# Start-up loads in another order, one row spread by TensorE, and four swaps in the last tile of a state-space and router kernel

## The chip, the cores and the metric

The kernel runs as one program on all 8 cores of one Trainium2 chip. Each core computes a quarter-sequence tile pair of the output by itself: there is no exchange between cores. The metric is the device time in microseconds (us) of the slowest core, and what is compared are medians of several executions.

## The reference

The input is x (4 sequences of 512 tokens, 512 wide) and a conditioning vector c (4 x 512). The modulation is `mod = silu(c) @ wmod`, cut into six rows sa, ca, ga, sb, cb, gb. Then:

```
h = layernorm(x) * (1 + ca) + sa
x = x + ga * mixer(h)      # in-projection, causal convolution with 4 taps, silu,
                           # state-space scan with per-head decays from dt,
                           # gating, group RMS norm, out-projection
h = layernorm(x) * (1 + cb) + sb
x = x + gb * ffn(h)        # linear layer plus a top-2 router over 8 low-rank experts
```

The mixer has 128 heads in 8 groups. `dt` is a projection of h, too: `softplus(h @ wdt + bias)`; its running sums inside a chunk give the exponentials of the decays.

## The kernel before

**Work of one core.** A core has 256 tokens of its own and recomputes 256 tokens of prefix, so its layer norm and its projections run over 4 tiles of 128 tokens. The main loop runs over 16 steps T (8 groups, 2 token tiles each, NT = 16). Each engine has its own instruction list, written out by hand and joined by semaphores: an engine executes its list strictly in order, so a wait holds everything behind it. Products run as three fp16 matmuls (high times high, low times high, high times low), and ScalarE makes the high part (`split_hi`, `s_head`, `x_head`, `gT_head`) while VectorE or GpSimd makes the rest (`split_lo`, `scores_rest`, `x_rest`, `gT_rest`).

**The start (each engine's `lead`).** SyncE's queue (SP) issues four loads of x (256 KB each), then `load_wmod(0)` and `load_wmod(1)` (1 MB each, two halves), `nw64`, and two weight pieces of 512 KB. ScalarE's queue issues at the same time, ahead of its own computing: the row of c copied to all 128 partitions (`silu_row <- cr_in.partition_broadcast(P)`, 256 KB written, each time from the same 2 KB), c and three small columns (tiny), the dt weights `wdt_raw` (256 KB) and the convolution's `conv_c` (200 KB). VectorE's list is

```
x_stats(0) .. x_stats(3); x_stats_end(); x_norm()
dtw_low()                    # waits for wdt_ld and for ScalarE's dtw_high
mod_columns(0); mod_columns(1)
mod_scale(); h_full(1); conv_scale(); h_low(0); ...
```

`mod_columns(n)` multiplies four 128x512 slices of a modulation chunk by silu(c) and sums along the row, and `load_wmod(2)` and `load_wmod(3)` wait for it. TensorE transposes the normed x, makes `dt_product` (dt = h @ wdt), then `modulation(2)` and `project(0)`, after which the convolution's taps begin (`tap0` on ScalarE, `tap` on VectorE).

**The end (each engine's `tail`).** It handles steps 14 and 15, then the second layer norm and the expert layer for token tiles 0 and 1. `out_half(15, h)` is half of the last out-projection (12 matmuls of 128x512, fp16), `mixed(i)`, `ffn_stats(i)` and `ffn_norm(i)` are tile i's residual and norm on VectorE, `ffn_transposes(i)`, `ffn_router(i)` and `ffn_base(i)` its fp32 matmuls, `route(i)` the top-2 selection (12 small chained VectorE instructions and one product), `ffn_turn(i)` and `ffn_lora(i)` what needs route's result.

Of the kernel before, what the change touches and what calls it, by code (L numbers as in the profile page):

```python
# [131 lines left out]
def build(nc, x_in, w_in, wdt_in, conv_in, small_in, d_in, nw_in,  # L132
          wb_in, bb_in, wlr_in, lb_in, c_in, cr_in, wmod_in, out):
    with ExitStack() as ctx:
# [76 lines left out]
        def mod_row(m):  # L211
# [3 lines left out]
        silu_row = yin[:, 0, :]  # L215
        gate_tmp = [state[0:1, 1, i * CH:(i + 1) * CH] for i in range(2)]
# [39 lines left out]
        dtw_step, dtps_done, dtp, scan_done, dlast_done, dtT_done, cols_done, dtc_done = (  # L256
            sem(n) for n in ("dtw_step", "dtps_done", "dtp", "scan_done", "dlast_done", "dtT_done", "cols_done", "dtc_done"))
# [131 lines left out]
        def _(sp):  # L389
# [67 lines left out]
            def lead():  # L457
                load_wmod(0)
                load_wmod(1)
                sp.dma_start(nw64[:], nw_in).then_inc(nw_ld, 16)  # L460
                load_piece(PRO_PIECES[0])
                load_piece(PRO_PIECES[1])
                load_wmod(2)
                load_piece(PRO_PIECES[2])
                load_piece(PRO_PIECES[3])
# [47 lines left out]
        def _(pe):  # L513
# [182 lines left out]

            def ln_transposes(k):
# [7 lines left out]
            def dt_product():  # L705

                pe.wait_ge(dtw_step, 2)
                three(sbank[:, :], lambda k: (dtw_hi[:, k, :], dtw_lo[:, k, :], hT_hi[:, k, :], hT_lo[:, k, :]), KT, hlo_done).then_inc(dtps_done, 1)
# [13 lines left out]
            def lead():  # L722
                for k in range(KT):
                    ln_transposes(k)
# [67 lines left out]
            def tail():  # L792
# [27 lines left out]
                ffn_transposes(0)  # L820
                ffn_router(0)
                out_half(NT - 1, 1)
# [14 lines left out]
        def _(act):  # L837
# [193 lines left out]
            def silu_both():  # L1031
                act.wait_ge(cr_ld, 16)
                A(silu_row, silu_row, ACT.Silu).then_inc(silu_step, 1)
                act.wait_ge(c_ld, 16)
                A(silu_c[:], c_sb[:], ACT.Silu).then_inc(silu_step, 1)
# [46 lines left out]
            def lead():  # L1082
                dtw_high()
                dt_a()
                silu_both()
# [64 lines left out]
            act.dma_start(silu_row, cr_in.partition_broadcast(P)).then_inc(cr_ld, 16)  # L1150
            act.dma_start(c_sb[:], c_in).then_inc(c_ld, 16)
            act.dma_start(small[:, 0:3], small_in).then_inc(small_ld, 16)
            act.dma_start(wdt_raw, wdt_in).then_inc(wdt_ld, 16)
            act.dma_start(conv_c[:], conv_in).then_inc(conv_ld, 16)
# [19 lines left out]
            def tail():  # L1174
# [12 lines left out]
                decay(NT - 1, 0)  # L1187
                s_head(NT - 1, 0)
                squares(NT - 2, 1)
                decay(NT - 1, 1)  # L1190
                split_hi(LAST_O[0])
                x_head(NT - 1, 1)
                norm(NT - 2)
                s_head(NT - 1, 1)
# [26 lines left out]
        def _(dve):  # L1221
# [444 lines left out]
            def tail():  # L1666
# [19 lines left out]
                split_lo(dve, V, LAST_O[0])  # L1686
# [276 lines left out]
```

## Time and profile before

| what | value |
|---|---|
| median of 3 runs | 619.66 us (619.08 to 620.73) |
| the profiled execution | 620.49 us |
| its span, slowest core (core 5) | 618.8 us |
| spans of cores 0 to 7 | 614.2, 614.4, 612.4, 614.6, 615.8, 618.8, 615.6, 611.8 us |
| mean granted TensorE clock, cores 0 to 7 | 0.971 to 0.988 |
| busy share on core 5: PE, DVE, ACT, POOL | 89%, 87%, 82%, 56% |

PE is TensorE, DVE VectorE, ACT ScalarE, POOL GpSimd, SPq and ACTq the queues that issue transfers. The span runs from a core's first to its last instruction. The time of an execution is 1.7 us more than the span of its slowest core. The median lies 0.83 us below the profiled execution.

### The profile page before, as it was taken

Reading aid. Unit: us, or ns where it says so; the run is one execution under the profiler, and the core shown is the slowest. Engines: PE = TensorE matmul, PEld = TensorE weight load, DVE = VectorE, ACT = ScalarE, POOL = GpSimd, SP = SyncE. Lnnn points to the kernel's source line nnn. Section 1 sums busy time; section 2 is a strip of 40 time slices with the busy share of each in tenths; the row PEclk is TensorE's granted clock in tenths of the full one; section 3 lists DMA queues with packets and bytes.
Section 4 is the critical chain, followed back from the end, with each engine's and each line's share of the span. In section 5 each row is a group of like instructions: output and inputs, shape, how many; then the busy total and the mean of one; then the engine's idle time right before and its main releaser. Section 6 shows DMA issues by size and latency. Waiting matters only on the chain.

```text
span 618.8 us, 9603 instructions; the slowest of 8 cores (611.8 to 618.8 us)
## 1 busy us (share of the span) xinstructions
PE 551.6 (89%) x3204; PEld 289.7 (47%) x3204; DVE 539.2 (87%) x821; ACT 505.3 (82%) x887; POOL 346.0 (56%) x283
## 2 busy tenths in 40 slices
PE   0497869869999999999999999999999999989876
PEld 0233435435455555555455555554555455545443
DVE  2849986989989898989898989899998989878954
ACT  1487798778979897998989897989798979898821
POOL 1000328556585838583859386756856585868421
PEclk9998979989999999999999999999999999999889
DMA  8957456065343525352445344444344342139000
GB/s 171 289 175 210 117 144 187 34 183 208 119 138 107 177 79 179 109 176 97 138 171 169 104 137 160 146 137 133 131 138 144 106 167 78 60 71 261 29 1 34
DMA packets 24818, 83.72 MB, mean 135 GB/s; under 512 B 3137, under 2 KB 3777, under 8 KB 24642
## 3 DMA queue, kind: packets, MB, share of 16 engines
q1 hardware_dynamic: 23778, 82.25, 42.7%
q10 hardware_dynamic: 992, 0.86, 1.0%
q8 instruction: 26, 0.43, 0.3%
q14 instruction: 22, 0.18, 0.1%
HBM read 82.44 MB, written 0.66 MB: 134 GB/s over the span
## 4 chain that ended last, share of the span: by engine, by line
ACT 31%; DVE 24%; PE 20%; issue 15%; POOL 4%; DMA 3%; SPq 1%; ACTq 0%; DVEq 0%; POOLq 0%
ACT dec L952 9%; DVE z L1234 6%; DVE wo_lo L371 6%; PE bank L522 4%; PE bank L524 4%; PE bank L523 4%; ACT z L876 4%; ACT L960 3%; ACT wo_hi L858 2%; ACT z L891 2%; DMA wo_lo<-in_wmod 2%; ACT dec L960 2%; PE bank L618 2%; ACT wg_hi L858 2%; DVE yin L1272 2%
## 5 line engine op out<-in xcount | busy, mean ns | idle before, releaser
L1234 DVE SCALAR_TENSOR_TENSOR z<-bank,conv_c,z 128x511 f32<-128x511 f32 (+3 forms) x240 | 171.3, 715 | 28.0 <-ACT z L876 25.5
L522 PE MATMUL bank<-hT_hi,wx_hi 128*128 128x512 f16 (+1 forms) x320 | 119.2, 373 | 5.7 <-DVE z L1234 5.4
L523 PE MATMUL bank<-hT_lo,wx_hi 128*128 128x512 f16 (+1 forms) x320 | 118.9, 371 | 0.0
L524 PE MATMUL bank<-hT_hi,wx_lo 128*128 128x512 f16 (+1 forms) x320 | 118.7, 371 | 0.0
L378 POOL TENSOR_TENSOR s_lo<-dec,s_hi 128x1024 f16<-128x1024 f32 x28 | 59.9, 2140 | 99.2 <-ACT s_hi L969 99.2
L876 ACT ACTIVATE z<-bank,conv_c 128x512 f32<-128x512 f32 x80 | 60.0, 750 | 32.2 <-PE bank L524 32.2
L952 ACT ACTIVATE dec<-dec,cols 128x128 f32<-128x128 f32 x256 | 78.3, 391 | 0.0
L1743 POOL TENSOR_TENSOR xdt_lo<-xdt,xdt_hi 128x512 f16<-128x512 f32 x32 | 41.0, 1281 | 34.0 <-ACT xdt_hi L977 34.0
L371 DVE SCALAR_TENSOR_TENSOR wx_lo<-raw,wx_hi 128x1024 f16<-128x1024 f32 x40 | 54.2, 1357 | 0.7 <-ACT wx_hi L858 0.2
L1757 POOL TENSOR_TENSOR g_sb<-xall,dcol 128x512 f32<-128x512 f32 x32 | 54.4, 1700 | 0.0
L371 DVE SCALAR_TENSOR_TENSOR wo_lo<-raw,nw,wo_hi 128x512 f16<-128x512 f32 x64 | 53.2, 881 | 0.9 <-ACT wo_hi L858 0.9
L385 POOL TENSOR_TENSOR g_sb<-g_sb,sg 128x512 f32<-128x512 f32 x28 | 42.1, 1504 | 20.6 <-DVE g_sb L1292 20.6
L522 PE MATMUL bank<-wg_hi,hT_hi 128*128 128x512 f16 x128 | 49.2, 384 | 3.1 <-ACT sg L924 3.0
L522 PEld LDWEIGHTS bank<-hT_hi,wx_hi 128*128 128x128 f16 x320 | 31.5, 98 | 42.1 <-DVE z L1234 8.5
L550 PE MATMUL bank<-ident,z 128*128 128x128 f32 x256 | 38.6, 273 | 12.6 <-DVE xall L1254 8.9
L586 PE MATMUL bank<-wo_hi,gT_hi 128*128 128x512 f16 x128 | 49.5, 387 | 0.2 <-DVE gT_lo L1263 0.2
L587 PE MATMUL bank<-wo_lo,gT_hi 128*128 128x512 f16 x128 | 49.3, 385 | 0.0
L523 PE MATMUL bank<-wg_lo,hT_hi 128*128 128x512 f16 x128 | 49.3, 385 | 0.0
L524 PE MATMUL bank<-wg_hi,hT_lo 128*128 128x512 f16 x128 | 49.2, 384 | 0.0
L588 PE MATMUL bank<-wo_hi,gT_lo 128*128 128x512 f16 x128 | 49.0, 383 | 0.0
L1309 DVE TENSOR_TENSOR dec<-dec,sc 128x1024 f32<-128x1024 f32 x32 | 48.3, 1510 | 0.7 <-ACT dec L960 0.2
L524 PEld LDWEIGHTS bank<-hT_hi,wx_lo 128*128 128x128 f16 x320 | 31.5, 99 | 35.2 <-issue 1.4
(195 smaller groups left out, 1326.7 us busy)
## 6 DMA issues: line engine op xcount, KB each, us to landing
raw<-in_w SPq DMA_DIRECT2D x104, 512.0 KB, 4.7
dec<-cum_dram SPq DMA_DIRECT2D x32, 512.0 KB, 4.7
wo_hi<-in_wmod SPq DMA_DIRECT2D x6, 512.0 KB, 8.1
wo_lo<-in_wmod SPq DMA_DIRECT2D x6, 512.0 KB, 10.6
xall<-in_x SPq DMA_DIRECT2D x4, 256.0 KB, 10.0
wg_hi<-in_wb SPq DMA_DIRECT2D x1, 1024.0 KB, 9.5
z<-gate_dram SPq DMA_DIRECT2D x2, 256.0 KB, 14.2
z<-in_x SPq DMA_DIRECT2D x2, 256.0 KB, 14.2
```

What stands on the lines that cost most here:

```text
L371: ins = V.scalar_tensor_tensor(lo, r, scale, hi, op0=ALU.mult, op1=ALU.subtract)
L378: e.tensor_tensor(s_lo[:, h, :], dec_buf(T, h), s_hi[:, h, :], ALU.subtract).then_inc(slo_done, 1)
L522: mm(out_ap, ah, bh, start=(k == 0), stop=False)
L523: mm(out_ap, ah, bl, start=False, stop=False)
L524: last = mm(out_ap, al, bh, start=False, stop=(k == n_k - 1))
L586: mm(obank[:, :], gT_hi[:, k, :], wo_hi[:, k, :], start=(k == 0), stop=False)
L587: mm(obank[:, :], gT_hi[:, k, :], wo_lo[:, k, :], start=False, stop=False)
L588: r = mm(obank[:, :], gT_lo[:, k, :], wo_hi[:, k, :], start=False, stop=(k == XB - 1))
L876: A(z[:, n % NZ, 0:w], proj[pos % NPB][:, 0:w], ACT.Identity, bias=conv_b(g, j), scale=conv_w(g, j, 3)).then_inc(tap0_done, 1)
L952: r = A(dk, dk, ACT.Relu, bias=minus_cum[:, k:k + 1])
L1234: V.scalar_tensor_tensor(z[:, n % NZ, s:w], proj[pos % NPB][:, 0:w - s], conv_w(g, j, 3 - s), z[:, n % NZ, s:w], op0=ALU.mult, op1=ALU.add ...
L1757: G.tensor_tensor(half(g_sb[:, T % 2, :], h), half(main_x(T // MT, T % MT), h), heads(head_cols(dcol, T // MT, h), HP), ALU.mult).then_inc ...
```

## The change

1. **c.** ScalarE's queue loads c as one row of 2 KB (`c_row`). TensorE spreads it over the partitions with one fp32 matmul against a row of ones (`spread_c`, ahead of the transposes), and ScalarE's silu reads it from that bank. `silu_both` moves ahead of `dtw_high` and `dt_a` on ScalarE.
2. **Loads.** `wdt_raw` and `conv_c` leave ScalarE's queue for SP's, behind `load_wmod(1)` and behind the first weight piece. `nw64` moves behind the third piece. VectorE's list at the start is as it was.
3. **Step 15.** On ScalarE `decay(15,1)` goes ahead of `s_head(15,0)`, and `s_head(15,1)` ahead of `norm(14)`. On VectorE `scores_rest(15,1)` goes ahead of `y_inter(15,1)`, and the first `split_lo` of the last pieces behind `y_all(15,0)`.
4. **Expert layer.** TensorE does `out_half(15,1)` ahead of `ffn_router(0)`. VectorE does `route(0)` after `ffn_norm(1)`.

```
@@ SP lead
                 load_wmod(0)
                 load_wmod(1)
-                sp.dma_start(nw64[:], nw_in).then_inc(nw_ld, 16)
+                sp.dma_start(wdt_raw, wdt_in).then_inc(wdt_ld, 16)
                 load_piece(PRO_PIECES[0])
+                sp.dma_start(conv_c[:], conv_in).then_inc(conv_ld, 16)
                 load_piece(PRO_PIECES[1])
                 load_wmod(2)
                 load_piece(PRO_PIECES[2])
+                sp.dma_start(nw64[:], nw_in).then_inc(nw_ld, 16)
@@ TensorE
+            def spread_c():
+                pe.wait_ge(const_ready, 5)
+                pe.wait_ge(cr_ld, 16)
+                mm(sbank[:, :], ones[0:1, 0:P], c_row, start=True, stop=True).then_inc(crow_done, 1)
@@ dt_product
                 pe.wait_ge(dtw_step, 2)
+                pe.wait_ge(silu_step, 1)
@@ TensorE lead
+                spread_c()
                 for k in range(KT):
                     ln_transposes(k)
@@ TensorE tail
                 ffn_transposes(0)
+                out_half(NT - 1, 1)
                 ffn_router(0)
-                out_half(NT - 1, 1)
                 ffn_base(0)
@@ ScalarE
-                act.wait_ge(cr_ld, 16)
-                A(silu_row, silu_row, ACT.Silu).then_inc(silu_step, 1)
+                act.wait_ge(crow_done, 1)
+                A(silu_row, sbank[:, :], ACT.Silu).then_inc(silu_step, 1)
@@ ScalarE lead
+                silu_both()
                 dtw_high()
                 dt_a()
-                silu_both()
@@ ScalarE queue
-            act.dma_start(silu_row, cr_in.partition_broadcast(P)).then_inc(cr_ld, 16)
+            act.dma_start(c_row, cr_in.rearrange("(o d) -> o d", o=1)).then_inc(cr_ld, 16)
             act.dma_start(c_sb[:], c_in).then_inc(c_ld, 16)
             act.dma_start(small[:, 0:3], small_in).then_inc(small_ld, 16)
-            act.dma_start(wdt_raw, wdt_in).then_inc(wdt_ld, 16)
-            act.dma_start(conv_c[:], conv_in).then_inc(conv_ld, 16)
@@ ScalarE tail
                 decay(NT - 1, 0)
+                decay(NT - 1, 1)
                 s_head(NT - 1, 0)
                 squares(NT - 2, 1)
-                decay(NT - 1, 1)
                 split_hi(LAST_O[0])
                 x_head(NT - 1, 1)
+                s_head(NT - 1, 1)
                 norm(NT - 2)
-                s_head(NT - 1, 1)
@@ VectorE tail
                 y_inter(NT - 1, 0)
-                split_lo(dve, V, LAST_O[0])
+                scores_rest(dve, V, NT - 1, 1)
                 y_inter(NT - 1, 1)
                 y_all(NT - 1, 0)
-                scores_rest(dve, V, NT - 1, 1)
+                split_lo(dve, V, LAST_O[0])
...
                 ffn_norm(0)
-                route(0)
                 mixed(1)
                 ffn_stats(1)
                 ffn_norm(1)
+                route(0)
                 route(1)
```

## Rows read from the trace of the kernel before

**Rows 1.** Span and mean granted clock of a core: core 1.

```profile
core 1: 614.4 us, clock 0.988
```

**Rows 2.** Timeline of core 5, start: start us, us, engine, line, operation [idle before].

```profile
2.19 0.94 ACTq L1153 DMA_DIRECT2D sg<-in_wdt  x1
...
9.35 0.58 SPq L460 DMA_DIRECT2D nw<-in_nw  x1
...
13.84 0.63 ACT L1039 ACTIVATE s_hi<-sg 128x512 f16<-128x512 f32 x1 [6.90 <-DMA sg<-in_wdt]
...
17.63 0.68 DVE L1473 SCALAR_TENSOR_TENSOR s_lo<-sg,s_hi 128x512 f16<-128x512 f32 x1
...
22.91 0.69 DVE L1334 SCALAR_TENSOR_TENSOR wo_lo<-wo_lo,yin 128x512 f32<-128x512 f32 x1 [0.92 <-DMA wo_lo<-in_wmod]
...
24.46 0.23 DVE L1481 TENSOR_SCALAR mod_pre<-mod_sb,small 128x8 f32<-128x8 f32 x1
```

**Rows 3.** DMA queues of core 5: us 4.5 to 6, then 0 to 10.1; q10 is ScalarE's.

```profile
q10 hardware_dynamic: 21, 0.04, 109.3%
...
q10 hardware_dynamic: 217, 0.26, 43.6%
```

**Rows 4.** Stage table, core 5: busy us (instructions) per engine, PEclk, DMA share, GB/s.

```profile
12.00:15.00 3.00, 0.00 (x0) 0.00 (x0) 2.01 (x6) 1.14 (x3) 0.26 (x1) 1.00 1.06 392
```

**Rows 5.** Landing of nw64's transfer after its issue: core 5, then core 1.

```profile
DMA to landing us min/median/max: 13.7/13.7/13.7
...
DMA to landing us min/median/max: 12.6/12.6/12.6
```

**Rows 6.** Timeline of core 1, start.

```profile
6.89 0.53 SPq L460 DMA_DIRECT2D nw<-in_nw  x1
...
20.83 0.23 DVE L1481 TENSOR_SCALAR mod_pre<-mod_sb,small 128x8 f32<-128x8 f32 x1
```

**Rows 7.** DMA queue q10 of core 1, us 0 to 6.3.

```profile
q10 hardware_dynamic: 249, 0.26, 21.4%
```

**Rows 8.** Timeline of core 5, first taps.

```profile
34.13 1.28 ACT L1064 ACT_TABLE_LOAD   x1
...
38.07 0.78 ACT L876 ACTIVATE z<-bank,conv_c 128x512 f32<-128x512 f32 x1 [2.01 <-PE bank L524]
```

**Rows 9.** Timeline of core 5, VectorE in step 15.

```profile
572.84 2.44 DVE L371 SCALAR_TENSOR_TENSOR wo_lo<-raw,nw,wo_hi 128x512 f16<-128x512 f32 x2
...
576.40 2.20 DVE L378 TENSOR_TENSOR s_lo<-dec,s_hi 128x1024 f16<-128x1024 f32 x1
```

**Rows 10.** Timeline of core 5, expert layer.

```profile
595.51 0.66 PE L761 MATMUL bank<-ident,xall 128*128 128x128 f32 x4 [1.04 <-DVE xall L1385]
...
596.81 1.88 PE L772 MATMUL bank<-wg_lo,xall 128*128 128x136 f32 x8 [0.64 <-ACT xall L1163]
...
598.73 0.17 DVE L1643 MAX8 rt<-bank 128x8 f32<-128x8 f32 x1 [3.28 <-PE bank L772]
...
601.66 0.29 DVE L1656 TENSOR_TENSOR BT<-bank,rt 128x128 f32<-128x128 f32 x1
...
602.35 0.69 DVE L1369 SCALAR_TENSOR_TENSOR xall<-bank,z 128x512 f32<-128x512 f32 x1 [0.40 <-PE bank L588]
...
605.56 0.55 DVE L1385 TENSOR_SCALAR xall<-xall,mv,lnr 128x512 f32<-128x512 f32 x1 [0.66 <-POOL lnr L1841]
...
608.76 3.60 PE L779 MATMUL bank<-wg_hi,xall 128*128 128x512 f32 x8
...
613.70 1.13 PE L790 MATMUL bank<-wg_lo,BT 128*128 128x512 f32 x2 [0.37 <-ACT BT L1172]
...
615.58 0.69 DVE L1664 TENSOR_TENSOR xall<-xall 128x512 f32<-128x512 f32 x1
```

**Rows 11.** Timeline of core 0, expert layer: first and last step.

```profile
591.39 0.66 PE L761 MATMUL bank<-ident,xall 128*128 128x128 f32 x4 [1.04 <-DVE xall L1385]
...
610.54 0.69 DVE L1664 TENSOR_TENSOR xall<-xall 128x512 f32<-128x512 f32 x1
```

**Rows 12.** Stage table, core 5, second half of the last out-projection.

```profile
598.40:600.60 2.20, 2.20 (x7) 0.76 (x6) 1.59 (x10) 0.30 (x2) 0.00 (x0) 0.50 0.00 0
```

More of the change, by code:

```diff
@@ L459, in lead @@
                 load_wmod(1)
-                sp.dma_start(nw64[:], nw_in).then_inc(nw_ld, 16)
+                sp.dma_start(wdt_raw, wdt_in).then_inc(wdt_ld, 16)
                 load_piece(PRO_PIECES[0])
+                sp.dma_start(conv_c[:], conv_in).then_inc(conv_ld, 16)
                 load_piece(PRO_PIECES[1])
@@ L464, in lead @@
                 load_piece(PRO_PIECES[2])
+                sp.dma_start(nw64[:], nw_in).then_inc(nw_ld, 16)
                 load_piece(PRO_PIECES[3])
@@ L695, in modulation, with spread_c @@
                 r.then_inc(modps_done, 1)
+            def spread_c():
+                pe.wait_ge(const_ready, 5)
+                pe.wait_ge(cr_ld, 16)
+                mm(sbank[:, :], ones[0:1, 0:P], c_row, start=True, stop=True).then_inc(crow_done, 1)
             def ln_transposes(k):
@@ L722, in lead @@
             def lead():
+                spread_c()
                 for k in range(KT):
@@ L820, in tail @@
                 ffn_transposes(0)
+                out_half(NT - 1, 1)
                 ffn_router(0)
-                out_half(NT - 1, 1)
                 ffn_base(0)
@@ L1187, in tail @@
                 decay(NT - 1, 0)
+                decay(NT - 1, 1)
                 s_head(NT - 1, 0)
                 squares(NT - 2, 1)
-                decay(NT - 1, 1)
                 split_hi(LAST_O[0])
                 x_head(NT - 1, 1)
+                s_head(NT - 1, 1)
                 norm(NT - 2)
-                s_head(NT - 1, 1)
                 gate_silu(NT - 1, 0)
@@ L1685, in tail @@
                 y_inter(NT - 1, 0)
-                split_lo(dve, V, LAST_O[0])
+                scores_rest(dve, V, NT - 1, 1)
                 y_inter(NT - 1, 1)
                 y_all(NT - 1, 0)
-                scores_rest(dve, V, NT - 1, 1)
+                split_lo(dve, V, LAST_O[0])
                 gate_product(dve, V, NT - 1, 0)
@@ L1704, in tail @@
                 ffn_norm(0)
-                route(0)
                 mixed(1)
@@ L1708, in tail @@
                 ffn_norm(1)
+                route(0)
                 route(1)
```

16 lines of the change are left out of this document (8 added, 8 removed).

## The prediction, as it was recorded

> **What bounds the kernel now.** I read the spans of all cores first, then the start of several cores in order of time, the DMA queues in short windows, and last the two ends of step 15 and of the expert layer. Three things are to be seen. First, the slowest core sets the time, and core 5 stands 4.4 us behind core 1 [rows 1]. Of these, 3.6 us are there already when the modulation's columns are done: 24.46 against 20.83 us [rows 2, 6]. The middle is alike on both, so a shift at the start goes one for one into the span. Second, VectorE's list at the start decides that moment: norm of x, `dtw_low` at 17.63, eight column products, `mod_pre` [rows 2]. TensorE's dt product, the modulation row and the first projection hang on it. Third, at the very end a chain of small steps runs from the transposes of tile 0 to the last addition, with TensorE and VectorE waiting for each other [rows 10].
>
> **Start, what is taken away.** The copy of c to all partitions is dear for its size. From 4.5 to 6 us its 21 packets fill the 16 DMA engines (109%) [rows 3], so that x can't come in. Up to its landing q10 took 43.6% of 10.1 us, which is 4.4 us of all engines; I take off 0.3 us, an estimate, for the tiny transfers behind it: 4.1 us. On core 1 it is 21.4% of 6.3 us, 1.35, less 0.3: 1.0 us [rows 7]. This explains most of core 5's lag. The 200 KB of conv now come behind the first piece: at the 392 GB/s of the stage from 12 to 15 us this takes 0.5 us out of the way [rows 4].
>
> **Start, what is added.** The dt weights were on ScalarE's queue and landed at 13.84, issued at 2.19; VectorE took them up at 17.63, so they were no wait [rows 2]. They now stand on SP's queue behind 2 MB of modulation, where nw64 stood. But `dtw_low` still stands ahead of the column products in VectorE's list. So behind its wait are queued all eight products, `mod_scale`, `h_full` and `conv_scale`, and for these wait ScalarE's h, the dt product and the loads of wmod 2 and 3. Where do they land? nw64 landed at 9.35 + 13.7 = 23.05 on core 5 and at 6.89 + 12.6 = 19.5 on core 1 [rows 2, 5, 6]. The new place has the same 2 MB and 1 MB of x ahead and the same 256 KB (now its own). So W = 23.05 - 4.1 - 0.5 = 18.4 on core 5 and 19.5 - 1.0 - 0.5 = 18.0 on core 1. From W on: ScalarE's half 0.63 plus a handover, 0.7; then from `dtw_low` to `mod_pre` 24.46 - 17.63 = 6.83, less the 0.92 of waiting for wmod 1, which is there by then: 5.9. Sum W + 6.6: 25.0 on core 5 (before 24.46: +0.5) and 24.6 on core 1 (before 20.83: +3.8). The change makes the cores alike: it hits the early ones and nearly spares the late one. Bounds for W are under the rivals.
>
> **Start, the rest.** `spread_c` is one fp32 product of 512 columns. The two fp32 matmuls that end the kernel take 1.13 us [rows 10]; with a slow clock twice that. TensorE has nothing else before the transposes and silu(c) is wanted only after W: nothing, and no gain either, since the row of c was in time already. Without that cover it would be 1.1 to 2.3 us. The load of conv has two slots of a piece between it and W and is wanted 7 us after W: nothing. nw64 is wanted long after. SP's queue holds no wait until wmod 2. That transfer is issued after the first four column products, so it moves with W, and with it the third piece and wmod 3; the queue is emptier then, so I cost it at nothing. It hides behind dt product and `project(0)`; uncovered it would cost what it is late. Since `dt_a` now comes after silu, the exponential's table is in place when dt needs it, and the load at 34.13 (1.28 us) falls away. But ScalarE then waits 2.01 us for TensorE at the first tap, so the 1.3 us go into that wait [rows 8]: nothing.
>
> By the Trainium skill (ScalarE: Activation LUTs, What ACT_TABLE_LOAD costs) a switch costs about 2.66 us with its drain, where the row shows 1.28 and the next instruction right behind. By the page 0.7 us would be left over beyond the 2.01 of cover, and the sum would be 0.7 us lower.
>
> **Step 15.** The two exponentials used one table before (no second load), so putting them together saves only a place: 1.0 us of ScalarE moves into its wait for VectorE. VectorE's row of work there has no gap from 572.84 on. With the new order it waits for `s_head(15,1)`, 0.5 to 1.1 us, after which the work is the same. Against that, `split_lo` (2.44 for two halves, where two others take 1.40) and `scores_rest` (2.20) ran beside GpSimd and were slowed by about 1 us each [rows 9]; one of them may get out of its way. Between -0.7 and +0.6 us: I take 0.
>
> **Expert layer.** Before, core 0 needs 591.39 to 611.23, 19.8 us, and core 5 595.51 to 616.27, 20.8 us, as TensorE's clock was 0.50 of full speed in the out-projection [rows 10 to 12]. New, from the start of the transposes: 0.66; `out_half(15,1)`, 12 matmuls that need 2.6 us at full clock (an estimate from half the clock's 0.43 us each); VectorE from `mixed(1)` to the end of `ffn_norm(1)`, 602.35 to 606.11, 3.8; `route(0)`, 598.73 to 601.95, 3.2. TensorE uses this time for `ffn_router(0)` and `ffn_base(0)` (1.0 and 3.4), then the transposes of tile 1, and then stands still for 1.4 us: `ffn_turn(0)` waits for `route(0)` and holds `ffn_router(1)`. This is the new wait. Then turn 0.3; router 1.0 (its inputs lie ready; 1.88 when it was fed [rows 10]); base 3.4; first lora 0.9; turn and copy 0.6; last lora 1.1; VectorE 1.45. Sum 19.1 us. Gain 0.7 on core 0 and its like, 1.7 on core 5.
>
> **Sum.** Core 5: 618.8 + 0.5 + 0 - 1.7 = 617.6. Core 1: 614.4 + 3.8 - 0.7 = 617.5. The others come out below. So the slowest span falls by 1.2 us, and I put that on the median: 619.66 - 1.2 = 618.5 us. (The profiled execution was 620.49, 1.69 above its span and 0.83 above the median; in its terms 619.3.) About 0.3%, 1.9 us, is what a measurement of this kernel can tell from no change.
>
> **Rivals.**
> - *The gain at the start is larger.* With the repeated reads gone, all of x comes in sooner. 3.3 MB at 392 GB/s are 8.4 us [rows 4]; from the first issues at 3 us, with 1.5 us to report, 13 us. Half-way between that and 18.4, W = 16. Core 1 then has 615.5, core 5 615.2, and the time is 616.5. For it: the copy's packets plainly stop the others. Against: core 1, hardly troubled by it, had nw64 as late as 19.5 [rows 5, 6]. Chance 0.30.
> - *Slower: the wait for the dt weights is not paid back.* If core 5's late start has another cause and only bytes count, 456 KB less are 1.2 us: W = 21.9 and `mod_pre` at 28.5, +4.0; with -1.7 at the end 621.1 of span, 622.0 us. It decides from W = 21.4 on core 5. For it: nothing in VectorE's order makes way for the late weights. Against: 109% of the DMA engines in that one queue. Chance 0.18.
> - *The low clock stays with the last out-projection.* At 0.50 of the clock [rows 12] its 12 matmuls take 5.2 us, 2.6 more: core 5 at 620.2, 621.1 us; core 0's gain of 0.7 would be a loss of 1.9. For it: TensorE was idle ahead of it, and still is, though for a shorter time. Chance 0.10.
> - *The forecast.* W near 18, tail at 19.1: 618.5, with its own range 616.8 to 620.2. Chance 0.42.
>
> **Numbers.** The range reaches from the larger gain to the edge of the slower case: 616.0 to 621.8. Faster by over 0.3% (below 617.8): all but a little of the first rival and a fifth of the forecast, 0.36. Slower (above 621.5): 0.18. Within: 0.46.
>
> **What will show it.** Right: VectorE stands idle just ahead of L1473's successor for the DMA of sg, on every core, and `mod_pre` comes at 24 to 25 us on all of them, within 1 us; the landing of x on core 5 is 3 us sooner; q10 has hardly any share. TensorE idle about 1.4 us ahead of the turn of tile 0, and 19.1 us from the transposes of tile 0 to the last addition. No table load at dt's exponential, and ScalarE's wait ahead of the first tap longer instead. Wrong: the dt weights landing before the norm of x is done, or after 21 us; low clock in the last product; VectorE's row in step 15 ending more than 1 us away from where it was.

## The result, and the profile after

The changed kernel takes 623.18 us (median), the kernel before, beside it, 619.94; the ratio is 1.0037 with a 95% interval of 1.0020 to 1.0055, so it is slower by 0.37%. The forecast was 618.5 us, with a range of 616.0 to 621.8: wrong in sign, and the time lies outside the range. In the experiments the chip often gave some cores a lower clock for a long part of an execution; such executions are left out of every time below and such cores of every span (what is left is called undisturbed), so some experiments have only spans and moments within the trace.

The first thing to read is the span of each core of the changed kernel:

```profile
core 0: 616.1 us, clock 0.970
...
core 5: 616.0 us, clock 0.967
...
core 7: 621.5 us, clock 0.972
```

The mean of the eight is 617.5 us, where before it was 614.7, and the slowest went from 618.8 to 621.5 (its execution from 620.49 to 623.18). I cut every span at two moments, `mod_pre` and the transposes of tile 0, and took the mean of the eight cores (2.5 us follow the last addition in both kernels):

| mean of 8 cores, us | before | after | difference | slowest core: before (core 5), after (core 7) |
|---|---|---|---|---|
| start to `mod_pre` | 21.97 | 23.39 | +1.4 | 24.46, 24.31 |
| `mod_pre` to the transposes of tile 0 | 569.97 | 570.49 | +0.5 | 571.1, 571.8 |
| transposes of tile 0 to the last addition | 20.17 | 21.08 | +0.9 | 20.76, 22.88 |

The three differences add up to 2.9, and the mean span grew by 2.8. Between the two slowest cores the start is the same (-0.15), the middle brings +0.7 and the end +2.1: together +2.7, which is the whole. These are two different cores. Core 5 itself, on which the forecast was built, fell from 618.8 to 616.0, and core 7 rose from 611.8, the shortest span of all, to 621.5.

**The start** (timeline of core 7 of the changed kernel; columns as in [rows 2]):

```profile
3.28 2.04 PE L703 MATMUL bank<-yin,dec 1*128 1x512 f32 x2 [3.28 <-DMA yin<-in_cr]
3.93 0.69 DVE L1465 BATCH_NORM_STATS2 bn<-xall 128x6 f32<-128x512 f32 x1 [2.73 <-DMA xall<-in_x]
...
17.74 0.63 ACT L1049 ACTIVATE s_hi<-sg 128x512 f16<-128x512 f32 x1 [11.70 <-DMA sg<-in_wdt]
18.39 1.28 ACT L1053 ACT_TABLE_LOAD   x1
18.48 0.69 DVE L1481 SCALAR_TENSOR_TENSOR s_lo<-sg,s_hi 128x512 f16<-128x512 f32 x1 [5.62 <-ACT s_hi L1049]
...
19.68 0.20 ACT L1053 ACTIVATE small<-small 128x1 f32<-128x1 f32 x1
...
24.31 0.23 DVE L1489 TENSOR_SCALAR mod_pre<-mod_sb,small 128x8 f32<-128x8 f32 x1
```

x is there at 3.9 us and `spread_c` (L703) is long over when its result is wanted. Then VectorE stands idle for 5.62 us in front of `dtw_low` (L1481), for ScalarE's half of the dt weights, which landed at 17.7. From there to `mod_pre` it is a fixed row of work: 5.8 us, where [rows 2] had 6.8 with one wait in it.

**The end** (timeline of the same core; TensorE, VectorE and GpSimd):

```profile
596.10 0.66 PE L771 MATMUL bank<-ident,xall 128*128 128x128 f32 x4 [1.04 <-DVE xall L1393]
...
600.11 3.60 PE L789 MATMUL bank<-wg_hi,xall 128*128 128x512 f32 x8
...
603.06 0.17 DVE L1651 MAX8 rt<-bank 128x8 f32<-128x8 f32 x1
...
603.26 1.32 DVE L1652 TENSOR_SCALAR rt<-rt 128x8 f32<-128x8 f32 x1
603.29 1.27 POOL L1854 TENSOR_TENSOR xall<-xall,wg_lo 128x512 f32<-128x512 f32 x1 [0.73 <-DVE xall L1393]
...
603.54 0.60 PE L771 MATMUL bank<-ident,xall 128*128 128x128 f32 x4
...
607.42 0.48 PE L796 MATMUL bank<-ident,BT 128*128 128x128 f32 x1 [3.28 <-DVE BT L1664]
...
607.69 2.02 PE L782 MATMUL bank<-wg_lo,xall 128*128 128x136 f32 x8
...
609.50 5.56 PE L789 MATMUL bank<-wg_hi,xall 128*128 128x512 f32 x8
...
618.29 0.69 DVE L1672 TENSOR_TENSOR xall<-xall 128x512 f32<-128x512 f32 x1
```

L771 are the transposes, L782 `ffn_router`, L789 `ffn_base`, L796 `ffn_turn`. TensorE stands still for 3.28 us ahead of the turn of tile 0 (forecast: 1.4). The router behind it takes 2.02 us, and `ffn_base(1)` 5.56 where `ffn_base(0)`, the same eight products, took 3.60. The stage table of this core tells why (us from:to, length, busy of PE, PEld, DVE, ACT, POOL, then the granted clock, DMA share, GB/s):

```profile
602.00:605.00 3.00, 2.14 (x8) 0.90 (x7) 2.30 (x6) 0.38 (x3) 1.82 (x2) 1.00 0.00 0
605.00:608.00 3.00, 0.58 (x3) 0.58 (x4) 2.05 (x10) 1.31 (x4) 0.00 (x0) 0.77 0.00 0
608.00:611.00 3.00, 3.00 (x10) 2.18 (x10) 1.08 (x7) 0.47 (x3) 0.00 (x0) 0.50 0.00 0
611.00:614.00 3.00, 3.00 (x5) 1.20 (x4) 1.73 (x8) 0.00 (x0) 0.00 (x0) 0.59 0.00 0
614.00:617.00 3.00, 2.63 (x8) 1.01 (x6) 1.00 (x2) 0.28 (x1) 0.00 (x0) 1.00 0.00 0
```

The granted clock is full before the idle stretch and half (1.2 GHz) right behind it, on this core for about 6 us. Five of the eight cores show a drop there: core 7 needs 22.9 us from the transposes to the last addition, the other four 21.3 to 21.6, with some 3 us at half clock. Cores 0, 3 and 4 do not; they need 19.88 us, which is no less than the 19.84 of [rows 11]: even at full clock the new order of the expert layer gains nothing. On these three a drop came earlier, as the stage table of core 0 has it, whose idle stretch is in the second row:

```profile
590.00:593.00 3.00, 3.00 (x9) 1.06 (x7) 2.01 (x5) 0.22 (x1) 0.55 (x1) 0.50 0.03 5
...
602.00:605.00 3.00, 0.03 (x1) 0.04 (x1) 2.53 (x13) 1.69 (x6) 0.10 (x1) 1.00 0.00 0
605.00:608.00 3.00, 3.00 (x14) 2.02 (x15) 1.49 (x9) 0.47 (x3) 0.00 (x0) 1.00 0.00 0
```

**Step 15.** The stretch that holds the change runs from VectorE's second `dec<-dec,sc` of the step to the transposes of tile 0. Before it is 24.4 us on seven of eight cores, as on core 5 (the transposes are at 595.51 in [rows 10]); core 4 has 24.9:

```profile
571.11 1.21 DVE L1309 TENSOR_TENSOR dec<-dec,sc 128x1024 f32<-128x1024 f32 x1
```

After, on core 7, the transposes are at 596.10, 24.7 us behind:

```profile
571.43 1.22 DVE L1317 TENSOR_TENSOR dec<-dec,sc 128x1024 f32<-128x1024 f32 x1
...
573.76 1.98 DVE L379 TENSOR_TENSOR s_lo<-dec,s_hi 128x1024 f16<-128x1024 f32 x1 [0.52 <-ACT s_hi L979]
...
576.86 2.34 DVE L372 SCALAR_TENSOR_TENSOR wo_lo<-raw,nw,wo_hi 128x512 f16<-128x512 f32 x2
```

`s_lo` (L379) now stands ahead of `split_lo` (L372) and waits 0.52 us for ScalarE's `s_hi`; both are only 0.1 to 0.2 us shorter than in [rows 9]. The other cores of the changed kernel have 24.7 (four more), 25.2 (cores 3 and 4) and 26.0 us (core 0). The mean went from 24.4 to 25.0, so the whole +0.5 of the middle lies here. Of it 0.3 us strike every core. Cores 0, 3 and 4 have 0.5 more, with the low clock just ahead of the transposes, as core 4 had before. And on core 0 ScalarE waits for the weights of the last out-projection, where in the kernel before it had the second exponential to do (1.04 us):

```profile
568.09 1.34 ACT L868 ACTIVATE wo_hi<-raw,nw 128x512 f16<-128x512 f32 x2 [1.59 <-DMA raw<-in_w]
```

There VectorE's wait grows from 0.52 to 1.45 us. Four more cores have such a wait of ScalarE, of 0.25 to 1.14 us, but VectorE's stretch is not longer by it.

Between core 5 before and core 7 after this stretch differs by only 0.3; the other 0.4 us of their middle lie ahead of step 15, where the change has nothing.

### The profile page after: what moved, and what is told of

Read it like the earlier page. It is cut to its first block, busy times and chain, and to the rows that moved or that the text cites. A ratio compares the mean times of both kernels' runs of the same rounds, so it can differ in the third digit from the quotient of the medians.

```text
span 621.5 us, 9607 instructions; the slowest of 8 cores (616.0 to 621.5 us)
## 1 busy us (share of the span) xinstructions
PE 553.0 (89%) x3206; PEld 290.4 (47%) x3206; DVE 539.7 (87%) x821; ACT 503.4 (81%) x886; POOL 345.9 (56%) x283
## 4 chain that ended last, share of the span: by engine, by line
ACT 31%; DVE 25%; PE 20%; issue 15%; POOL 4%; DMA 3%; SPq 1%; ACTq 0%; DVEq 0%; POOLq 0%
ACT dec L962 8%; DVE z L1242 6%; DVE wo_lo L372 6%; PE bank L525 4%; PE bank L527 4%; PE bank L526 4%; ACT z L886 4%; ACT L970 3%; ACT wo_hi L868 3%; ACT z L901 2%; ACT dec L970 2%; PE bank L621 2%; DMA sg<-in_wdt 2%; DVE yin L1280 2%; ACT wg_hi L868 2%
## 5 line engine op out<-in xcount | busy, mean ns | idle before, releaser
L379 POOL TENSOR_TENSOR s_lo<-dec,s_hi 128x1024 f16<-128x1024 f32 x28 | 59.9, 2140 | 99.9 <-ACT s_hi L979 99.9
L372 DVE SCALAR_TENSOR_TENSOR wx_lo<-raw,wx_hi 128x1024 f16<-128x1024 f32 x40 | 54.2, 1356 | 0.7 <-ACT wx_hi L868 0.2
L372 DVE SCALAR_TENSOR_TENSOR wo_lo<-raw,nw,wo_hi 128x512 f16<-128x512 f32 x64 | 52.8, 876 | 1.5 <-ACT wo_hi L868 1.5
L386 POOL TENSOR_TENSOR g_sb<-g_sb,sg 128x512 f32<-128x512 f32 x28 | 42.0, 1503 | 20.6 <-DVE g_sb L1300 20.6
L526 PEld LDWEIGHTS bank<-hT_lo,wx_hi 128*128 128x128 f16 x320 | 31.5, 98 | 35.0 <-issue 8.0
```

The lines of the kernel that those rows point to most:

```text
L372: ins = V.scalar_tensor_tensor(lo, r, scale, hi, op0=ALU.mult, op1=ALU.subtract)
L379: e.tensor_tensor(s_lo[:, h, :], dec_buf(T, h), s_hi[:, h, :], ALU.subtract).then_inc(slo_done, 1)
L526: mm(out_ap, ah, bl, start=False, stop=False)
```

## One third of the change at a time

The change has three separate places, so three kernels have one each.

**start_only** is the changed kernel with step 15 and the expert layer in their old order.

> The kernel before with the changes of the start alone (c spread by TensorE, silu first, dt and conv weights behind the modulation). Theory A (the end costs, not the start): mod_pre comes at 22.8 to 24.3 us on all cores as in the changed kernel, rows of step 15 and of the expert layer as before; the slowest core keeps its place, so the time is within 0.3% of before, 618.5 to 620.5 us. Rival B (the start costs): the later columns on the early cores and the new wait for the dt weights show in the slowest core too, 621 to 623 us.

Measured: `mod_pre` at 22.7 to 24.7 us on all cores; x at 3.6 to 4.4. TensorE doesn't wait ahead of the turn of tile 0, and on cores with a full clock the end takes 19.8 us, or 20.8 where the clock was low in the last out-projection, as on core 5 of the kernel before. Cores 6 and 7 have spans of 617.5 and 617.8 us; there is no time to compare, so the expected 618.5 to 620.5 us are not tested. The moments of the start are those of the changed kernel, and neither the wait nor the low clock behind it belongs to the start.

**step15_only** is the kernel before with the new order of step 15.

> The kernel before with the swaps of step 15 alone. Theory A: the second gate silu of step 15 comes 0.3 to 0.6 us later after the first than in the kernel before (6.2 instead of 5.8 us), as VectorE waits for the second s_head and the work that was slowed beside GpSimd is slowed all the same; time +0.1 to +0.7 us. Rival (no effect, what I forecast): interval 5.8 us, time unchanged.

Measured: the gates (ScalarE's two `gate_silu` of step 15) are 5.7 to 7.1 us apart, on six of eight cores over 6. The distance of the gates is a poor measure, though: in the kernel before it is 5.7 us on six cores and 6.2 on two, and the stretch down to the transposes is 24.4 us on both kinds. By that stretch the four cores of this trace with a full clock there have 24.7 us, against 24.4 before. So the new order costs 0.3 us, the lower end of theory A's 0.3 to 0.6, and the forecast of no effect fails by that. The one undisturbed time is 619.4 us, against 617.7 to 619.2 (3) of the kernel before.

**expert_only** is the kernel before with these edits alone:

```
                 ffn_transposes(0)
+                out_half(NT - 1, 1)
                 ffn_router(0)
-                out_half(NT - 1, 1)
...
-                route(0)
                 mixed(1)
                 ffn_stats(1)
                 ffn_norm(1)
+                route(0)
```

> The kernel before with the two swaps of the expert layer alone. Theory A: TensorE stands still about 3.3 us ahead of the first turn; from the transposes of tile 0 to the last addition 20 us on cores at full clock and 22 to 23 us on cores whose clock falls to half after that wait (base product of tile 1 at 5.0 to 5.6 us instead of 3.6); time +1 to +3 us, 621 to 622.5 us. Rival (my forecast): 19.1 us, time 0.7 to 1.7 us below before.

Measured: 620.33 and 621.53 us, against 618.19, 619.15 and 617.74 of the kernel before on the same chip (2 to 3 us more; the first lies below the 621 to 622.5 that was expected). All eight cores have the 3.28 us and a low clock behind them, and need 21.3 to 22.9 us, 1.5 to 3 more than the usual 19.84 of before. The slowest such end (TensorE of core 3 of this kernel; here L786 is the turn, L779 the base):

```profile
602.16 0.47 PE L786 MATMUL bank<-ident,BT 128*128 128x128 f32 x1 [3.28 <-DVE BT L1656]
...
604.24 5.56 PE L779 MATMUL bank<-wg_hi,xall 128*128 128x512 f32 x8
```

So the edit that was to gain 0.7 to 1.7 us loses by itself. Two questions remain: does the wait or the clock behind it cost the time, and why is the wait 3.3 us and not 1.4?

## Is it the wait, or the clock behind it?

**filled_wait** leaves the wait as long as it is and gives TensorE something to do in it:

```
                 ffn_transposes(1)
+                for k in range(13):
+                    mm(proj[2][:, :], gT_hi[:, k % XB, :], wo_hi[:, k % XB, :], start=True, stop=True)
                 ffn_turn(0)
```

> The changed kernel, with 13 matmuls of 128x512 (fp16, into a bank that nobody reads any more, about 2.8 us of work at full clock) between the transposes of tile 1 and ffn_turn(0), where TensorE stood still for 3.28 us. The output is untouched. Theory A (the idle stretch itself lowers the clock of what follows): ffn_base(1) takes 3.6 us on all cores instead of 3.6 to 5.6, router(1) 1.1, and the stretch from the transposes of tile 0 to the last addition is 19.9 us on all cores, as on the three cores that kept their clock. Theory B (the low clock has another cause, such as the heavy step 15 before it): some cores still show 4 to 5.6 us for ffn_base(1) and 21 to 23 us for the stretch.

Measured, TensorE of core 7 (L836 are the products that nobody needs):

```profile
602.63 2.97 PE L836 MATMUL bank<-wo_hi,gT_hi 128*128 128x512 f16 x13
606.07 0.33 PE L796 MATMUL bank<-ident,BT 128*128 128x128 f32 x1 [0.47 <-DVE BT L1666]
606.23 1.10 PE L782 MATMUL bank<-wg_lo,xall 128*128 128x136 f32 x8
607.17 3.60 PE L789 MATMUL bank<-wg_hi,xall 128*128 128x512 f32 x8
```

`ffn_base(1)` takes 3.60 us on all eight cores, and the end 19.88 to 19.94 on all eight. Useless work makes the end up to 3 us shorter. Theory A holds: the idle stretch costs its own length once, and the low clock of what follows a second time.

**router1_first** fills it with work that is needed anyway:

```
                 ffn_transposes(1)
-                ffn_turn(0)
                 ffn_router(1)
+                ffn_turn(0)
                 ffn_base(1)
```

> The changed kernel with TensorE's router product of tile 1 ahead of the turn of tile 0. Theory A (the turn's wait holds the router, and its length lowers the clock): the wait is split in two of 1 to 2 us, the base product of tile 1 starts 0.8 us sooner and its clock stays full on most cores; time 1 to 3 us below the changed kernel, 620 to 621.5 us. Rival (the clock falls for another reason, for instance the time since the last low stretch): only 0.8 us of gain, the long base product stays on as many cores as before, 622 us or more.

Measured on the four undisturbed cores: 19.00, 19.00, 19.01 and 20.52 us. TensorE's wait is split in two, 1.27 us ahead of the router, whose input ScalarE still copies, and 0.55 us ahead of the turn (core 4):

```profile
602.16 1.45 PE L782 MATMUL bank<-wg_lo,xall 128*128 128x136 f32 x8 [1.27 <-ACT xall L1171]
604.17 0.33 PE L796 MATMUL bank<-ident,BT 128*128 128x128 f32 x1 [0.56 <-DVE BT L1664]
...
604.33 3.61 PE L789 MATMUL bank<-wg_hi,xall 128*128 128x512 f32 x8
```

This is the 19.1 us of the forecast, got by an order that the change doesn't have. One core still fell to the low clock (its base took 5.02), so two short waits make the drop rarer and don't exclude it. There is no time to compare, so the expected 620 to 621.5 us are not tested. Over all kernels that have the 3.28 us (the changed one, expert_only, dt_split_later, step15_head_first, dt_back_only) 35 of 40 cores had a slow `ffn_base(1)`. The five that had not, cores 0, 3 and 4 above and two more, all had a low stretch just ahead of the transposes of tile 0. That alone does not protect a core: four of the 35 had one there too, ending somewhat earlier, and fell all the same (core 1 of step15_head_first is one).

## Why the wait is 3.3 us

**bias_later** holds GpSimd's `ffn_bias(1)` back until tile 0's route is done:

```
                 ffn_rstd(1)
+                pool.wait_ge(fhw_done, 1)
                 ffn_bias(1)
```

> The changed kernel, with GpSimd's ffn_bias(1) held back until ffn_norm(1)'s neighbour, the router's copy for tile 0 to fp16 (fhw_done), is done, so that it no longer runs beside route(0)'s second instruction. Theory A (the two share something and the small VectorE instruction waits for GpSimd's 1.27 us): that instruction takes 0.23 instead of 1.32 us, TensorE's wait ahead of ffn_turn(0) shrinks from 3.28 to about 2.2 us, and the stretch from the transposes to the last addition is 1.1 us shorter. Theory B (the 1.32 us are the instruction's own or its wait for the router's result): nothing changes.

Measured (core 0, VectorE, TensorE and GpSimd):

```profile
598.57 0.23 DVE L1652 TENSOR_SCALAR rt<-rt 128x8 f32<-128x8 f32 x1
...
601.64 0.33 PE L796 MATMUL bank<-ident,BT 128*128 128x128 f32 x1 [2.19 <-DVE BT L1664]
601.67 1.27 POOL L1854 TENSOR_TENSOR xall<-xall,wg_lo 128x512 f32<-128x512 f32 x1 [3.80 <-DVE BT L1664]
```

The instruction of 8 columns falls from 1.32 to 0.23 us, the wait from 3.28 to 2.19, and the end is 18.8 us on five of the six cores whose clock was full there; on the sixth it fell behind the wait, and the end took 20.54. Theory A holds: a VectorE instruction of 8 columns that meets GpSimd's 1.27 us over 512 columns lasts until that is over. The one undisturbed time is 619.92 us.

## Step 15 once more

**step15_head_first** tests whether what was queued behind ScalarE's wait for the weights is what is late:

```
-                split_hi(LAST_O[0])
                 x_head(NT - 1, 1)
                 s_head(NT - 1, 1)
+                split_hi(LAST_O[0])
                 norm(NT - 2)
```

> The changed kernel, with one edit in ScalarE's list of step 15: x_head(15,1) and s_head(15,1) stand ahead of split_hi of the last projection's first half. In the changed kernel ScalarE waits there for the DMA of that half's weights (1.59 us on core 0), and VectorE, whose scores_rest(15,1) now comes ahead of its own half of the split, waits 1.45 us for s_head(15,1). Theory A (the exponential that was moved ahead used to fill ScalarE's wait for these weights, and what was queued behind it is now late): VectorE's wait ahead of s_lo goes, and from the first to the second gate of the step it takes 5.3 to 5.8 us instead of 6.2 to 6.6. Theory B (the 0.4 us come from instructions slowed beside GpSimd): still 6.2 to 6.6.

Measured: 5.7 us between the gates on all eight cores, which is the sign that theory A named. But the stretch from the second `dec<-dec,sc` to the transposes is 24.7 us on seven of the eight (25.2 on core 1, with a low clock just ahead of the transposes), as on the undelayed cores of the changed kernel, and not the 24.4 of before. VectorE of core 7 has the same wait as before this edit:

```profile
571.59 1.97 DVE L379 TENSOR_TENSOR s_lo<-dec,s_hi 128x1024 f16<-128x1024 f32 x1 [0.53 <-ACT s_hi L979]
```

So theory A fits what is peculiar to core 0 above, and not the 0.3 us that every core loses. For those the rows leave this: `s_lo` needs ScalarE's `s_hi` (1.06 us) of a product that VectorE has just made, and with the new order one instruction of 0.7 us stands between the two, where before there were 4 us of work. No run moves `scores_rest` alone, so this is argued and not shown. What is shown is that the new order gives nothing here, with either order of ScalarE.

## The start: which half helps, which half costs

**c_spread_only** keeps TensorE's spread of c and silu's new place, and leaves the weights where they were. **weights_moved_only** is the reverse, on the kernel before. The edit that tells the first from the changed start:

```
-                sp.dma_start(wdt_raw, wdt_in).then_inc(wdt_ld, 16)
+                sp.dma_start(nw64[:], nw_in).then_inc(nw_ld, 16)
                 load_piece(PRO_PIECES[0])
-                sp.dma_start(conv_c[:], conv_in).then_inc(conv_ld, 16)
...
             act.dma_start(small[:, 0:3], small_in).then_inc(small_ld, 16)
+            act.dma_start(wdt_raw, wdt_in).then_inc(wdt_ld, 16)
+            act.dma_start(conv_c[:], conv_in).then_inc(conv_ld, 16)
```

> The kernel before, with the spread of c over the partitions by TensorE and silu ahead of the dt weights' split alone: the dt weights and conv stay on ScalarE's queue, and the norm's weights ahead of x. Theory A (the copy of c with its repeated reads was what held x back on the late core): x is there at 3.5 to 5 us on every core, mod_pre at 19 to 21 us on every core, earlier than before (20.4 to 24.5) and than with the whole change (22.8 to 24.3), since the dt weights are there in time. Theory B (the move of the weights is what brought x in sooner): x at 5.7 to 9.3 us as before, mod_pre up to 24 us on some cores.

> The kernel before, with the weights of dt and conv moved to SP's queue behind the modulation and the norm's weights behind them, and c still copied to all partitions by the DMA. Theory A (the copy holds x back): x at 5.5 to 9 us with differences of 2 us or more between cores, the dt weights at 17 to 23 us and mod_pre at 23 to 28 us, later than with the whole change on most cores. Theory B (the move alone brings x in sooner): x at 3.5 to 5 us and mod_pre at 23 to 24.5 us on all cores.

Measured:

| | x there, us | dt weights taken up | `mod_pre`, all cores (mean) | time |
|---|---|---|---|---|
| before | 5.7 to 9.3 | 9.9 to 14.6 | 20.4 to 24.5 (21.97) | 618.0 to 618.9 (5) |
| c_spread_only | 3.5 to 4.3 | 8.4 to 10.3 | 18.6 to 20.6 (19.44) | 615.59 (1) |
| weights_moved_only | 5.8 to 7.8 | 18.1 to 20.9 | 26.0 to 28.8 (27.33) | 623.92, 624.03 |
| the whole change | 3.5 to 4.4 | 16.2 to 17.7 | 22.8 to 24.3 (23.39) | 621.1 to 625.0 |

(The first three times are of one chip; weights_moved_only has a ratio of 1.0086, 1.0062 to 1.0110.) Theory A holds for both: the copy is what held x back, and spreading c by TensorE alone gains 2.5 us on the mean. The move of the weights costs 4.0 us on top of it (2.2 to 5.3, core by core), and 5.4 where the copy stays. The wait vanishes where the weights stay on ScalarE's queue (core 2 of c_spread_only, the latest of its cores): VectorE takes them up at 14.19 with no wait.

```profile
10.26 0.63 ACT L1047 ACTIVATE s_hi<-sg 128x512 f16<-128x512 f32 x1 [4.59 <-DMA sg<-in_wdt]
...
14.19 0.68 DVE L1481 SCALAR_TENSOR_TENSOR s_lo<-sg,s_hi 128x512 f16<-128x512 f32 x1
```

The DMA queues of us 0 to 8 show the copy (core 7 of weights_moved_only, then core 7 of the changed kernel; packets, MB, share of the 16 engines):

```profile
q10 hardware_dynamic: 355, 0.26, 28.5%
xall<-in_x SPq DMA_DIRECT2D x4, 256.0 KB, 8.4
```

```profile
q10 hardware_dynamic: 289, 0.01, 2.1%
xall<-in_x SPq DMA_DIRECT2D x4, 256.0 KB, 4.5
```

The tiles of x land 4.5 us after their issue, where with the copy they need 8.4.

**dt_split_later** keeps the weights' new place and moves the instruction that waits for them:

```
                 x_norm()
-                dtw_low()
                 mod_columns(0)
+                dtw_low()
                 mod_columns(1)
```

> The changed kernel, with VectorE's dtw_low between the first four and the last four column products instead of ahead of all eight. Theory A (at the start the wait for the dt weights stands ahead of work that does not need them): mod_pre comes 2 to 4 us sooner than the 22.8 to 24.3 us of the changed kernel on every core, about 20 to 21 us, and the whole span shortens by as much. Theory B (the modulation's own weights end the wait at that place): mod_pre stays within 1 us of where it was.

Measured: `mod_pre` at 20.1 to 21.9 us, 2.4 us sooner on the mean (20.98 against 23.39). On core 5 VectorE has four products done when it comes to wait for the dt weights, and waits 2.66 us, where it waited 4.40 in the changed kernel:

```profile
12.52 0.69 DVE L1342 SCALAR_TENSOR_TENSOR wo_hi<-wo_hi,yin 128x512 f32<-128x512 f32 x1
...
17.71 0.69 DVE L1481 SCALAR_TENSOR_TENSOR s_lo<-sg,s_hi 128x512 f16<-128x512 f32 x1 [2.66 <-ACT s_hi L1049]
...
21.09 0.23 DVE L1489 TENSOR_SCALAR mod_pre<-mod_sb,small 128x8 f32<-128x8 f32 x1
```

From `mod_pre` to the transposes it is 569.9 us (mean of the four undisturbed cores), as ever: what is gained at the start goes through.

## The parts put together

**dt_back_only** is the whole change, with the edit of c_spread_only.

> The changed kernel with the weights of dt and conv back on ScalarE's queue and the norm's weights back ahead of x; everything else of the change stays. Theory A (the place of these weights alone costs 4 us on every core, and step 15 and the end of the expert layer cost 0.5 and up to 3 us): mod_pre at 18.6 to 20.6 us instead of 22.8 to 24.3, last stretch still 19.9 to 22.9 us, time 617 to 618.5 us, ratio to the kernel before 0.995 to 0.998. Theory B (something else of the change costs more): 620 us or more.

Measured: 618.40, 619.22, 619.63 and 619.79 us; the one undisturbed run of the kernel before beside it has 617.99. `mod_pre` is at 18.4 to 21.1. The slowest core of the trace needs 22.83 us for the end. I expected at most 618.5 by theory A and at least 620 by B, and three of the four times lie between. Against the changed kernel's 623.18 the move of the weights alone accounts for some 3.7 us of time. Against the kernel before, the start is 2.5 us sooner on the mean (19.52), and the rest of the change takes all of it back: the time is set by the worst of eight cores, and seven of eight have the low clock at the end.

**all_mended** has `dtw_low` as in dt_split_later, step 15 in the old order, router1_first and bias_later. **all_mended_head** is the same with step 15 as in step15_head_first.

> The changed kernel with four edits: dtw_low behind the first four column products, step 15 in the old order, ffn_router(1) ahead of ffn_turn(0), and ffn_bias(1) held back. If the parts add up: start 2 to 4 us sooner, step 15 0.4 us shorter, last stretch 18 to 19 us on all cores instead of 19.9 to 22.9. Against the kernel before: slowest core's start 3 us sooner, end 1 to 2 us shorter, so 615 to 616 us against 619.7, ratio 0.993 to 0.995. If only the end is mended and the start is bound by the modulation's weights: 618 us, ratio 0.997.

> The kernel with four edits (dtw_low behind the first four column products, the router of tile 1 ahead of the turn of tile 0, the bias held back, and in place of step 15's old order the new one with s_head(15,1) ahead of split_hi). If step 15 in the new order is only as good as the old one: spans of 610 to 613 us on cores with an undisturbed clock, as before this edit. If the new order with the head first gains: the two gates 5.3 us apart and spans 0.4 us shorter. Against the kernel before 0.988 to 0.993.

Measured: the end is 17.9 us on all sixteen cores, with no wait ahead of the turn, and the spans of undisturbed cores are 609.8 to 612.7 and 609.4 to 613.5 us (before: 611.8 to 618.8). There is one undisturbed time, 614.75, of the second, against 618.0 to 618.9 (5). The two edits of the end add up: 0.9 and 1.1 us off 19.9 make 17.9. The meeting with GpSimd has not gone, it has moved: on core 0 of all_mended `ffn_bias(1)` runs from 601.47 to 602.74 and now meets the same instruction of `route(1)`, which takes 1.17 us and ends at 602.77; there `ffn_base(1)` covers it. From `mod_pre` to the transposes it is 570.2 and 570.5 us, and within it the stretch of step 15 is 24.4 us in the old order and 24.7 in the new one, on cores without late weights or a low clock.

**cheap_start_old15** and **cheap_start_head** have the weights back on ScalarE's queue in place of the moved `dtw_low`.

> The start of dt_back_only, step 15 in the old order, ffn_router(1) ahead of ffn_turn(0), and ffn_bias(1) held back. If the parts add up: mod_pre at 18.6 to 20.6 us, 570 us from there to the transposes of tile 0, 17.9 us to the last addition, 2.5 us to the end: 609 to 611 us of span on the slowest core, 612 us of time, ratio to the kernel before 0.988. If TensorE's clock or the DMA's late pieces take something back: 614 us or more.

> As cheap_start_old15, but with step 15 in the new order and s_head(15,1) ahead of split_hi. The two mended orders of step 15 were within 0.3 us of each other before (570.2 and 570.5 us from mod_pre to the transposes): 612 us again, ratio 0.988. If the new order gains where the weights come in time: up to 0.7 us less, 611.3.

Measured: cheap_start_old15 613.42, 614.34 and 614.36 us; cheap_start_head 614.58, and 616.47 with two cores at a lower clock throughout the end. The kernel before had 617.99 beside them, and 617.7 to 620.2 in the ten undisturbed ones of all experiments. So the first beats both kernels: its median of 614.34 is 0.7% below the 618.5 that is the median of those ten (with a single run of before beside it there is no interval). It is about 2 us above what I expected: its slowest core has 20.19 us to `mod_pre` and 17.92 for the end, as expected, but 572.0 and not 570 in between. One of these 2 us lies in step 15, where ScalarE waits 1.49 us for the last weights (25.3 us instead of 24.4); the other is the difference from core to core.

```profile
core 5: 612.6 us, clock 0.987
```

The end of its core 5 (L780 the router, L794 the turn, L787 the base): nothing stands still ahead of the turn.

```profile
600.90 1.45 PE L780 MATMUL bank<-wg_lo,xall 128*128 128x136 f32 x8 [0.64 <-ACT xall L1171]
602.45 0.33 PE L794 MATMUL bank<-ident,BT 128*128 128x128 f32 x1
602.62 3.61 PE L787 MATMUL bank<-wg_hi,xall 128*128 128x512 f32 x8
```

## Why the prediction was wrong

- **Start: the mechanism held, its sizes did not.** "The change makes the cores alike: it hits the early ones and nearly spares the late one." W, the moment at which the dt weights are taken up, was 16.2 to 17.7 us (forecast 18.0 to 18.4), `mod_pre` 22.8 to 24.3 (24.6 to 25.0), and VectorE was idle in front of `dtw_low` on every core. By core, `mod_pre` moved by -1.6 on core 5 (forecast +0.5) and +2.6 on core 1 (forecast +3.8), which lies between the forecast and its rival of the larger gain. On core 7 it moved by +3.9.
- **The rest of the start held.** `spread_c` took 2.04 us, within the 1.1 to 2.3, and is covered. The load of the table ahead of dt's exponential is gone (on core 5 none lies between 18.2 and 38.1 us), and the saving went into the wait ahead of the first tap, as argued: 3.60 us on core 5 against the 2.01 of [rows 8], and that tap comes 14.0 us after `mod_pre` against 13.6. The 2.66 us of the Trainium skill (ScalarE: Activation LUTs, What ACT_TABLE_LOAD costs) aren't seen: the load at 18.39 above takes 1.28 us and the next instruction stands right behind it at 19.68. The 0.7 us that the page's figure would have left over weren't gained.
- **Step 15: taken as 0 within -0.7 and +0.6.** The order costs 0.3 us on every core, and the mean is +0.5, near the bad end. The forecast saw VectorE's wait for `s_head`, "0.5 to 1.1 us" (0.52 on core 7, 1.45 on core 0), and set against it that one of two slow instructions "may get out of its way". Neither did (1.98 and 2.34 us on core 7). It did not see that late weights of the last out-projection can reach VectorE through ScalarE, as on core 0.
- **Expert layer: the step that failed.** TensorE "then stands still for 1.4 us" was 3.28, and "Sum 19.1 us" was 19.88 at full clock and 21.3 to 22.9 on five of eight cores. There are two errors. The wait: `route(0)`, put down as 3.2 us from [rows 10], took 4.3 (603.06 to 607.37), as its second instruction met GpSimd's `ffn_bias(1)`, which it had not met in the old order; bias_later shows it. The rest of the difference costs no time: 0.6 us are a slip, as the forecast's own terms have TensorE done at 8.3 us (0.66, 2.6, 1.0, 3.4 and 0.6 for the transposes) and `route(0)` at 10.3, which is 2.0 and not 1.4, and 0.2 are TensorE being through sooner. The clock: everything behind the wait was priced at full clock, though [rows 12] show that it can be half in this part, and the rival of the low clock looked for it only at the last out-projection. There the new order did what was hoped: `ffn_base(0)` starts 3.95 to 4.01 us after the transposes on all eight cores, and none has core 5's lost microsecond. The clock fell after the new wait instead. filled_wait shows that cost alone, up to 3 us.
- **The sum, and the core that it rests on.** For the slowest core of each trace the terms of "Core 5: 618.8 + 0.5 + 0 - 1.7" came out as 618.8 - 0.15 + 0.7 + 2.1 = 621.5. The gain of 1.7 was the only term that carried the forecast below no change, and it is the one with the wrong sign. "The others come out below" is the other premise that failed: core 7 came out at 621.5, where 611.8 + 3.9 for its start, 2.8 for its middle and 3.0 for its end meet on one core. Core 5 was late in the one execution that was profiled. In the ten undisturbed ones beside the experiments it has 611.5 to 616.6 us and is the slowest once; seven different cores are. So what the change does to the late core of one trace says little of the time, and the mean of the start, +1.4 us, was to be counted with the end.
- **Luck.** Core 1 was forecast at 617.5 us and has 617.6: -1.2 at the start, -0.5 in the middle and +2.1 at the end against the terms of the forecast nearly cancel. Of all times named, the slower rival's 622.0 us is the nearest to 623.18, but its cause did not happen: it needs the dt weights at 21.4 us or later on core 5, and they came at 16.3.

## What to carry to other kernels

An instruction that waits stands in front of everything behind it in its list: before a transfer is moved back, move its consumer back too, or leave it on the queue that was free (4.0 us here on the mean, which ate a gain of 2.5). Where a new order leaves TensorE idle for some microseconds, price what follows it at half clock as well as at full, and look for work to put there: the next tile's router was nearly ready and gave the 19.0 us that had been forecast. On eight cores the slowest sets the time, so a cost that strikes five of eight cores counts in full. Look at several executions before you build on the core that is late: here it was another one nearly each time. And to measure one stretch, start it right ahead of the change and end it behind: the two gates inside step 15 moved with the order itself, while the stretch down to the transposes was the same within 0.05 us on most cores and showed 0.3.

## What the hardware showed that was not expected

- A stand of 3.28 us of TensorE was followed by half the granted clock on 35 of 40 cores, on most for some 3 us, on four for 6. A stand of 2.19 us was followed by it on one of six, stands of 1.27 and 0.55 us on one of four, and with none over 0.64 us between the transposes of tile 1 and `ffn_base(1)` (filled_wait and the four kernels with both edits of the end) the clock stayed full on all 38 cores that had it full there. In the old order, without this wait, it fell there on 2 of 34 cores, and on 9 others it was half in the last out-projection, which cost 0.9 to 1.0 us; in the new order that was so on none of 40. All five cores that kept the clock after 3.28 us had come through a low stretch shortly before, and four that had done so fell. What decides between the cores stays open.
- A VectorE instruction over 8 columns took 1.32 us instead of 0.23 beside a GpSimd one over 128x512: it isn't slowed in proportion, it lasts as long as that one (it ends at 604.58, GpSimd's at 604.56). The Trainium skill (SBUF — State Buffer, SBUF: two separate sides) says that the port pair that the two share is an exclusive lock for the whole of an instruction, and that the loser blocks until it is free; VectorE needs the pair in a two-port mode or with two inputs in SBUF. The durations agree: by that rule the cost is what is left of GpSimd's instruction, whatever the size of VectorE's, and on core 0 of all_mended, where GpSimd starts 0.13 us ahead, it is 1.17. In the trace above the two start within 0.03 us, so it does not show which was first, and no run shows that this instruction uses two ports. A list of small instructions on the path is where such a meeting has to be looked for.
- A copy of one 2 KB row to 128 partitions, 256 KB in all, took 28.5% of 16 DMA engines over 8 us (core 7 of weights_moved_only), and the 256 KB tiles of x landed 3.9 us later than without it. TensorE spreads the same row in 2.0 us, while it has nothing else to do.
